# The order of gelu and copy on ScalarE in the units of a mixture of experts

## The chip, the cores and the metric

The kernel runs on one core of a Trainium2 chip. The metric is the device time of one execution in microseconds. The time of before is the median of three runs; one more execution was taken by the hardware profiler, and all rows below are of that one.

## What is computed

One layer of cross attention followed by a mixture-of-experts feed-forward, on 1024 tokens of width 128. The change touches only the experts. Cut to what matters:

```python
logits = flat @ router_w.T + router_b            # 8 experts, the best 2 count
topk_vals, topk_idx = lax.top_k(logits, 2)
topk_w = softmax(topk_vals)
for e in range(8):
    cw = sum(where(topk_idx == e, topk_w, 0.0), axis=-1)
    y = gelu(flat @ w1[e].T + b1[e], approximate=False)   # 128 -> 512
    y = y @ w2[e].T + b2[e]                                # 512 -> 128
    out = out + y * cw[:, None]
```

Every expert is computed for all tokens and weighted by its gate.

## The kernel before

All engines run programs written out by hand, tied by counting semaphores. Each 32-bit product is made of three products of fp32r numbers: every operand is kept as a high part (hi, a rounded copy) and a low part (lo, the full value minus hi), and hi x hi, hi x lo and lo x hi are summed in PSUM (SPLIT, L56).

The tokens are two chunks of 512 (CH). A unit u is one expert on one chunk: place(u) is expert u % 8, chunk u // 8, so there are 16 units. The 512 inner features are four quarters f of 128. What a unit does:

- up(u), TensorE, L850: four times three products 128x512 into the PSUM bank Hb[f] (S). It waits for gelu_done of the unit before, which frees the bank, and counts w1_done.
- gelus(u), ScalarE, L576 to L586: for each quarter the gelu with its bias, from Hb[f] to Hf[:, f] (it lies in V), at L582, then the hi copy of Hf[:, f] into Hs (it lies in QK), at L586. The gelu waits for w1_done and for h_lo of the same quarter of the unit before, which frees Hf[:, f]. The copy waits for gelu_done of its own gelu. The copy counts h_hi.
- hidden(u), VectorE, L1208: for each quarter lo = Hf - hi (lo_part, L935), counting h_lo.
- down(u), TensorE, L863: four times three products into Yb[u % 2] (Tb), each quarter waiting for its h_lo. It counts w2_done.
- gated(u), VectorE, L1215: (Yb + b2) times the gate (L1222), and the sum into acc (L1228).

TensorE's order is up(0), then for each u: up(u + 1), some extra work, down(u). VectorE's is hidden(0), the first chunk's gates (L1150 to L1158), then for each u: hidden(u + 1), gated(u), some extra work. The extra work of VectorE makes the second chunk's input out of the attention's output: after gated(2) come attended(2), split_lo(12) and input_statistics(2), after gated(3) split_lo(13) and experts_input(2) (L950), and TensorE's input_transposed(1) (L766 to L770) waits for that between up(5) and down(4). TensorE's gates_transposed(0) (L784 to L787) waits for the first gates between up(0) and up(1). ScalarE rounds some weights (split_hi, L519) between units 0, 2 and 3, and copies the second chunk's input behind unit 5.

The last unit's down is made in two halves of 256 tokens (last_down, L885 to L893). The first waits for h_lo quarter by quarter; the second waits for gated(14), counted by y_part. VectorE ends with last_gated (L1235 to L1245), statistics and the output. VectorE executes in its written order, so gated(14) stands behind hidden(15).

SP's queue loads the gates broadcast over the partitions (L251), and has no wait for ScalarE's semaphores of this part. GpSimd makes the lo parts of the weights (L351) and the powers for the norms (L359).

Of the kernel before, what the change touches and what calls it, by code (L numbers as in the profile page):

```python
# [41 lines left out]
FC = FF // P  # L42
# [16 lines left out]
def build(nc, x, ctx_t, wq, wk, wv, wout, rows, columns, w1_t, w2_t, out):  # L59
    stack = ExitStack()  # L60
    with stack:
# [133 lines left out]
        def place(u):  # L195
            return u % E, u // E
# [17 lines left out]
        def _(sp):  # L214
# [44 lines left out]
            for n, (ts, _) in enumerate(ENDS):  # L259
                sp.wait_ge(res_ok, n + 1)  # L260
                sp.dma_start(out[:, ts[0]:ts[-1] + 1, :], y_att[:, ts[0]:ts[-1] + 1, :]).then_inc(store, 16)
# [4 lines left out]
        def _(pool):  # L266
# [140 lines left out]
            for n, (ts, _) in enumerate(ENDS):  # L407
                power(ts, NORMS + 2 * len(GROUPS) + n + 1)
# [3 lines left out]
        def _(act):  # L412
# [162 lines left out]

            def gelus(u):  # L576

                for f in range(FC):
                    act.wait_ge(w1_done, FC * u + f + 1)
                    if u:  # L580
                        act.wait_ge(h_lo, FC * (u - 1) + f + 1)
                    act.activation(Hf[:, f, :], Hb[f], ACT.Gelu, bias=b1_sb[:, place(u)[0] * FC + f:place(u)[0] * FC + f + 1]).then_inc(gelu_done, 1)  # L582
                    if f == 0 and u > 1:
                        act.wait_ge(w2_done, u - 1)
                    act.wait_ge(gelu_done, FC * u + f + 1)
                    act.activation(Hs[:, 0, (u % 2) * FC + f, :], Hf[:, f, :], ACT.Copy).then_inc(h_hi, 1)  # L586

            for u in range(UNITS_E):
                gelus(u)
                if u == 0:  # L590
                    split_hi(10, 11)
                elif u == 2:
                    split_hi(12, 13)
                elif u == 3:
                    split_hi(14, 15)
                elif u == 5:
                    input_transposed(1, Rb)
# [749 lines left out]
```

## Time and profile before

| what | value |
|---|---|
| median of three runs | 318.47 us (316.94 to 318.61) |
| the profiled execution | 319.19 us |
| its span | 317.2 us |
| mean granted clock of TensorE | 0.961 |
| TensorE busy | 288.8 us, 91% |
| ScalarE busy | 223.7 us, 71% |
| VectorE busy | 229.0 us, 72% |
| gelu L582 | 64 of 676 ns |
| copy L586 | 64 of 632 ns |

The span is the time between the first and the last instruction of the profiled execution; 2.0 us of its time lie around it. Engines are PE (TensorE), DVE (VectorE), ACT (ScalarE), POOL (GpSimd); PEld is TensorE's load of weights. In a line of the timeline stand start, duration (of all that it merges), engine, line, operation, tiles, count, and in brackets the idle time of the engine before it with what ended it. PEclk is the granted clock as a share of 2.4 GHz; 0.50 is 1.2 GHz. Matmuls are pipelined, so a listed duration is longer than the distance to the next.

### The profile page before, as it was taken

The page shows a single profiled execution, that of the slowest core. Times are in us where ns is not written, and L with a number is a line of the kernel's source. Part 1 is how long each engine was busy: PE and PEld are TensorE (multiplying, and loading weights), DVE is VectorE, ACT ScalarE, POOL GpSimd, SP SyncE. Part 2 cuts the span into 40 slices and gives each one's busy share as a digit, 9 for nine tenths or more (in the row PEclk, how much of TensorE's full clock was granted, in tenths as well). Part 3 has the DMA queues.
Part 4 walks back from the last instruction along what each step waited for, and adds up shares of the span by engine and source line. Part 5 has one row for each costly group of instructions (what it writes and reads, how often), then busy time and mean ns, then how long its engine had stood idle before and what let it go on. Part 6 is the DMA issues. An engine that isn't in the chain of part 4 may idle for free.

```text
span 317.2 us, 5954 instructions
## 1 busy us (share of the span) xinstructions
PE 288.8 (91%) x1940; PEld 232.6 (73%) x1940; DVE 229.0 (72%) x581; ACT 223.7 (71%) x573; POOL 120.1 (38%) x215
## 2 busy tenths in 40 slices
PE   6689999999999999999999959829997998999991
PEld 5687977878777877887887735718785886888881
DVE  2898697868468674677747496466789588789786
ACT  3657677867578775687749596557899577989960
POOL 2696395534235332444334679430404310010001
PEclk9959999999999999999999998977999899999997
DMA  7900500000000000000000221401120110211220
GB/s 229 397 12 1 200 2 2 0 2 2 0 0 0 0 0 0 0 0 0 0 0 2 66 68 51 149 0 68 36 67 33 33 33 2 95 39 38 66 66 33
DMA packets 7763, 14.23 MB, mean 45 GB/s; under 512 B 944, under 2 KB 1968, under 8 KB 7744
## 3 DMA queue, kind: packets, MB, share of 16 engines
q1 hardware_dynamic: 7456, 13.67, 13.1%
q10 hardware_dynamic: 288, 0.32, 0.4%
q8 instruction: 10, 0.16, 0.2%
q14 instruction: 9, 0.07, 0.1%
HBM read 13.43 MB, written 0.56 MB: 44 GB/s over the span
## 4 chain that ended last, share of the span: by engine, by line
PE 67%; DVE 16%; ACT 8%; POOL 4%; issue 3%; DMA 1%; SPq 1%; DVEq 0%; POOLq 0%
PE Rb L606 18%; PE S L606 11%; PE Tb L873 10%; PE Ob L659 8%; PE Tb L646 8%; PE S L634 6%; DVE QK L935 3%; ACT V L582 2%; ACT Pr L456 2%; POOL Pr L313 2%; DVE big L935 2%; ACT QK L586 1%; PE Ob L606 1%; DVE tmp L1222 1%; DMA V<-in_wq 1%
## 5 line engine op out<-in xcount | busy, mean ns | idle before, releaser
L313 POOL TENSOR_SCALAR Pr<-Pr,rden 128x256 f32<-128x256 f32 x128 | 58.9, 479 | 89.9 <-DVE rden L1034 89.9
L456 ACT ACTIVATE Pr<-S,nm 128x256 f32<-128x256 f32 x128 | 58.8, 479 | 0.0
L582 ACT ACTIVATE V<-S,cols_sb 128x512 f32<-128x512 f32 x64 | 43.2, 676 | 17.7 <-PE S L606 17.7
L935 DVE TENSOR_TENSOR QK<-V,QK 128x512 fp32r<-128x512 f32 x64 | 42.5, 688 | 14.6 <-ACT QK L586 14.6
L606 PE MATMUL S<-xn2T,big 128*128 128x512 f32 x192 | 48.4, 403 | 0.0
L873 PE MATMUL Tb<-QK,big 128*128 128x512 f32 x180 | 45.5, 404 | 0.0
L606 PEld LDWEIGHTS S<-xn2T,big 128*128 128x128 f32 x192 | 37.4, 196 | 8.0
L586 ACT ACTIVATE QK<-V 128x512 fp32r<-128x512 f32 x64 | 40.5, 632 | 2.9
L1022 DVE TENSOR_REDUCE mx<-S 128x4 f32<-128x1024 f32 x32 | 39.1, 1222 | 2.2 <-PE S L634 0.8
L873 PEld LDWEIGHTS Tb<-QK,big 128*128 128x128 f32 x180 | 34.6, 194 | 7.4
L646 PE MATMUL Tb<-ident,Pr 128*128 128x128 f32 x256 | 34.3, 278 | 3.6 <-POOL Pr L313 3.5
L359 POOL TENSOR_TENSOR rstd<-ve,mhalf 128x2 f32<-128x2 f32 (+1 forms) x9 | 8.7, 970 | 76.0 <-DVE ve L945 76.0
L659 PE MATMUL Ob<-PT,V 128*64 128x256 f32 x256 | 35.3, 397 | 0.0
L646 PEld LDWEIGHTS Tb<-ident,Pr 128*128 128x128 f32 x256 | 29.5, 143 | 7.6 <-POOL Pr L313 5.2
L935 DVE TENSOR_TENSOR QK<-Rb,QK 128x512 fp32r<-128x512 f32 x24 | 16.6, 691 | 24.4 <-ACT QK L445 24.4
L634 PEld LDWEIGHTS S<-QK 64*128 64x128 f32 x384 | 25.3, 189 | 11.0 <-issue 7.5
L634 PE MATMUL S<-QK 64*128 64x256 f32 x384 | 31.9, 300 | 0.3 <-DVE QK L935 0.3
L606 PE MATMUL Rb<-big 128*128 x216 | 32.1, 293 | 0.0
L606 PEld LDWEIGHTS Rb<-big 128*128 128x128 f32 x216 | 27.2, 189 | 3.2 <-ACT yT L568 1.2
L456 ACT ACTIVATION_READ_ACCUMULATOR Pr<-S,nm 128x1 f32 x128 | 27.4, 214 | 0.0
L606 PE MATMUL Rb<-big,ctxV 128*128 128x512 f32 x90 | 24.8, 411 | 1.5 <-DVE QK L935 1.5
L1044 DVE COPY PT<-Tb 128x512 f32<-128x512 f32 x28 | 19.2, 686 | 6.9 <-PE Tb L646 6.9
(161 smaller groups left out, 415.8 us busy)
## 6 DMA issues: line engine op xcount, KB each, us to landing
Wraw<-in_w_t SPq DMA_DIRECT2D x16, 256.0 KB, 3.0
Pr<-cw_scratch SPq DMA_DIRECT2D x16, 256.0 KB, 3.1
Wraw<-in_wv SPq DMA_DIRECT2D x2, 512.0 KB, 7.9
PT<-in_wk SPq DMA_DIRECT2D x1, 768.0 KB, 6.2
acc<-in_wout SPq DMA_DIRECT2D x1, 512.0 KB, 9.2
V<-in_wq SPq DMA_DIRECT2D x1, 384.0 KB, 4.7
x_sb<-in_x SPq DMA_DIRECT2D x1, 384.0 KB, 6.6
yT<-in_ctx_t SPq DMA_DIRECT2D x1, 384.0 KB, 7.6
```

The source lines that it names most:

```text
L313: last = pool.tensor_scalar(Pr[:, p % 2, h, q, :], Pr[:, p % 2, h, q, :], rden[:, p % 4, h * QT + q:h * QT + q + 1], 1.0, ALU.mult, ALU.mult)
L456: last = act.activation(Pr[:, p % 2, h, q, :], S[:, p % 2, h, q * M:(q + 1) * M], ACT.Exp, bias=nm[:, p % 4, i:i + 1], scale=SCALE, accum_ ...
L582: act.activation(Hf[:, f, :], Hb[f], ACT.Gelu, bias=b1_sb[:, place(u)[0] * FC + f:place(u)[0] * FC + f + 1]).then_inc(gelu_done, 1)
L586: act.activation(Hs[:, 0, (u % 2) * FC + f, :], Hf[:, f, :], ACT.Copy).then_inc(h_hi, 1)
L606: last = pe.matmul(dst, a, b_, start=n == 0, stop=n == len(steps) - 1)
L634: last = pe.matmul(S[:, p % 2, h, q * M:(q + 1) * M], QK[rows, i, p, q * P:(q + 1) * P], QK[rows, j, p, N:N + M], start=n == 0, stop=n == ...
L646: last = pe.transpose(Tb[:, h, k * N + q * P:k * N + (q + 1) * P], Pr[:, p % 2, h, q, k * P:(k + 1) * P], ident[:, :])
L659: last = pe.matmul(Ob[h * DH:(h + 1) * DH, 0:N], V[:, k, head * DH:(head + 1) * DH], PT[:, p % 2, h, k * N:(k + 1) * N], start=k == 0, sto ...
L873: last = pe.matmul(Yb[u % 2], Ws[:, e, 1, x_, f * P:(f + 1) * P], Hs[:, y_, (u % 2) * FC + f, :], start=f == 0 and n == 0, stop=f == FC - ...
L935: return dve.tensor_tensor(dst, full, hi.bitcast(F32), ALU.subtract)
L1022: dve.tensor_reduce(mx[:, p % 4, :], S[:, p % 2, :, :].rearrange("p h (t m) -> p (h t) m", m=M), AX.X, ALU.max, negate=True).then_inc(mx_o ...
L1044: dve.tensor_copy(PT[:, p % 2, 0, :], Tb[:, 0, :]).then_inc(pt_sb, 1)
```

## The change

Only gelus(u) changes. Its loop body is cut into gelu(f) and high(f), each with the waits that it had, and they are issued in the order gelu 0, gelu 1, copy 0, gelu 2, copy 1, gelu 3, copy 2, copy 3. All tiles, semaphores and their counts stay as they are.

```diff
             def gelus(u):
 
-                for f in range(FC):
+                def gelu(f):
                     act.wait_ge(w1_done, FC * u + f + 1)
                     if u:
                         act.wait_ge(h_lo, FC * (u - 1) + f + 1)
                     act.activation(Hf[:, f, :], Hb[f], ACT.Gelu, bias=b1_sb[:, place(u)[0] * FC + f:place(u)[0] * FC + f + 1]).then_inc(gelu_done, 1)
+
+                def high(f):
                     if f == 0 and u > 1:
                         act.wait_ge(w2_done, u - 1)
                     act.wait_ge(gelu_done, FC * u + f + 1)
                     act.activation(Hs[:, 0, (u % 2) * FC + f, :], Hf[:, f, :], ACT.Copy).then_inc(h_hi, 1)
+
+                gelu(0)
+                for f in range(1, FC):
+                    gelu(f)
+                    high(f - 1)
+                high(FC - 1)
```

## Rows read from the trace of the kernel before

**Rows 1.** The page: busy time of the engines.
```profile
PE 288.8 (91%) x1940; PEld 232.6 (73%) x1940; DVE 229.0 (72%) x581; ACT 223.7 (71%) x573; POOL 120.1 (38%) x215
```

**Rows 2.** The waits, 196 to 317 us: waiter, releaser, total us, times, longest.
```profile
DVE QK L935 <- ACT QK L586: 14.6, 28, 0.8
...
PE Ob L787 <- DVE cw L1158: 6.6, 2, 5.7
```

**Rows 3.** The chain that ended last: start us, us, what.
```profile
244.18 4.33 PE Tb L873 x12
...
298.24 2.72 PE Tb L873 x12
```

**Rows 4.** The timeline of the last unit, ScalarE.
```profile
301.68 0.69 ACT L582 ACTIVATE V<-S,cols_sb 128x512 f32<-128x512 f32 x1 [0.30 <-PE S L606]
...
302.46 0.63 ACT L586 ACTIVATE QK<-V 128x512 fp32r<-128x512 f32 x1
...
303.00 0.67 ACT L582 ACTIVATE V<-S,cols_sb 128x512 f32<-128x512 f32 x1
...
306.19 0.63 ACT L586 ACTIVATE QK<-V 128x512 fp32r<-128x512 f32 x1
```

**Rows 5.** The timeline of ScalarE in the attention, an Exp and what follows it.
```profile
179.63 0.47 ACT L456 ACTIVATE Pr<-S,nm 128x256 f32<-128x256 f32 x1
179.98 0.20 ACT L456 ACTIVATION_READ_ACCUMULATOR Pr<-S,nm 128x1 f32 x1
```

**Rows 6.** The timeline of unit 0 and the first gates.
```profile
204.68 0.69 ACT L582 ACTIVATE V<-S,cols_sb 128x512 f32<-128x512 f32 x1 [1.57 <-PE S L606]
...
209.12 0.63 ACT L586 ACTIVATE QK<-V 128x512 fp32r<-128x512 f32 x1
...
209.78 0.69 DVE L935 TENSOR_TENSOR QK<-V,QK 128x512 fp32r<-128x512 f32 x1 [0.54 <-ACT QK L586]
...
212.38 1.02 PE L787 MATMUL Ob<-ident,cw 128*8 128x128 f32 x4 [5.69 <-DVE cw L1158]
```

**Rows 7.** The timeline from unit 3 to the second chunk's input.
```profile
228.66 0.69 ACT L582 ACTIVATE V<-S,cols_sb 128x512 f32<-128x512 f32 x1 [0.98 <-PE S L606]
...
233.83 0.69 DVE L935 TENSOR_TENSOR QK<-V,QK 128x512 fp32r<-128x512 f32 x1 [0.55 <-ACT QK L586]
...
238.47 2.49 DVE L935 TENSOR_TENSOR QK<-V,QK 128x512 fp32r<-128x512 f32 x4
...
242.87 0.60 DVE L950 TENSOR_SCALAR xn<-xn,mv,rstd 128x128 f32<-128x128 f32 x2
...
243.52 0.66 PE L770 MATMUL Rb<-ident,xn 128*128 128x128 f32 x4 [1.98 <-DVE xn L950]
```

**Rows 8.** The timeline of the end, VectorE and TensorE's weight loads.
```profile
306.01 1.25 PEld L893 LDWEIGHTS Tb<-QK,big 128*128 128x128 f32 x9
...
306.85 0.69 DVE L935 TENSOR_TENSOR QK<-V,QK 128x512 fp32r<-128x512 f32 x1 [0.55 <-ACT QK L586]
307.46 0.74 DVE L1222 SCALAR_TENSOR_TENSOR tmp<-Tb,cols_sb,Pr 128x512 f32<-128x512 f32 x1
307.60 0.42 PEld L893 LDWEIGHTS Tb<-QK,big 128*128 128x128 f32 x3 [0.33 <-DVE QK L935]
...
308.26 1.49 PEld L893 LDWEIGHTS Tb<-QK,big 128*128 128x128 f32 x12 [0.25 <-DVE tmp L1222]
...
310.06 0.48 DVE L1241 SCALAR_TENSOR_TENSOR tmp<-Tb,cols_sb,Pr 128x256 f32<-128x256 f32 x1
```

**Rows 9.** Stretches of the windows view: busy PE, PEld, DVE, ACT, POOL; then PEclk, DMA.
```profile
214.00:216.00 2.00, 2.00 (x6) 1.56 (x5) 1.24 (x5) 1.25 (x3) 0.00 (x0) 0.50 0.04 8
216.00:218.00 2.00, 2.00 (x7) 1.57 (x7) 1.31 (x2) 1.94 (x5) 0.00 (x0) 0.66 0.43 150
...
245.00:246.00 1.00, 1.00 (x3) 0.75 (x3) 0.87 (x2) 0.85 (x2) 1.00 (x1) 0.50 0.00 0
...
264.00:265.00 1.00, 0.55 (x5) 0.48 (x6) 0.96 (x5) 0.97 (x3) 0.00 (x0) 1.00 0.00 0
```

## The prediction

> **What bounds the kernel now.** I read the engines' shares first, then who waited for whom in the experts' part, then the chain that ended last, and last the timeline at the three places where that chain leaves TensorE. TensorE is busy 91% of the span [rows 1]. In the experts' part its long waits are few: for the gates (cw, made by VectorE) twice, 6.6 us in all and 5.7 of it the first time [rows 2], and 2.0 us for the second chunk's normalized input (xn, also VectorE) [rows 7]. VectorE waited 28 times, 14.6 us in all, for ScalarE's copies [rows 2]. So the question is which of these 28 waits ends on the path to TensorE.
>
> In the middle of the part the chain is made of TensorE alone: twelve products take 2.72 us, so a unit (12 of up, 12 of down) takes 5.44 us [rows 3]. ScalarE in such a unit: gelu begins at 301.68 after 0.30 us of waiting for TensorE, its copy at 302.46, the next gelu at 303.00, the last copy at 306.19 [rows 4]. From a copy's start to the next gelu's start are 0.54 us, less than the 0.63 us that the copy lasts: neighbours that don't depend on each other overlap by 0.09 to 0.10 us. From a gelu's start to its own copy's are 0.70 us in the later pairs (303.00 to 306.19 is 3.19 = 3 x 0.70 + 2 x 0.54): that copy waits for the gelu's 0.67 us and a semaphore. ScalarE thus fills 5.14 of 5.44 us and is not the bound. VectorE's second halves (lo) are made as each copy ends, and TensorE reads them a unit later. In a steady unit an earlier copy is worth nothing, since TensorE's 5.44 us cover it.
>
> **The change, part by part.** Nothing is added or removed: 64 gelus, 64 copies, the same waits. Each gelu but a unit's first moves ahead of the copy of the quarter before.
>
> *Price of a gelu followed by something that doesn't need it.* No row of before shows it. Nearest are the Exps of the attention, which have a bias from SBUF as the gelu does: one lasts 0.47 us, and what follows it on ScalarE begins 0.35 us later, so the overlap is 0.12 [rows 5]. The copy overlaps by 0.09. I take 0.10: gelu to next start 0.67 - 0.10 = 0.57 us. Bounds: 0.53 (as good as a copy), and 0.70 (no overlap at all, as now). The Trainium skill (ScalarE: Activation LUTs, What ACT_TABLE_LOAD costs) speaks for a smaller gain: an ACTIVATE with a pointer bias lasts about 280 ns + 0.833 ns per element, one without 186 ns + 0.833 ns, and neighbours overlap by 93 ns. For 512 elements that is an estimated 0.61 us from gelu to next and 0.52 from copy to next, and each of the three gains below would be 0.09 us smaller, their sum 1.0 us. Its overlap agrees with the rows; its duration for the gelu, an estimated 0.71 us, doesn't. The rows show 0.67 us for this very gelu, so the sum goes by 0.57.
>
> *What holds the next gelu.* Gelu 1 stands directly behind gelu 0 and waits for TensorE's second quarter, a quarter of 2.72 = 0.68 us after the first. So the unit runs: gelu 0 at 0, gelu 1 at 0.68, copy 0 at 1.25, gelu 2 at 1.79, copy 1 at 2.36, gelu 3 at 2.90, copy 2 at 3.47, copy 3 at 4.01. Copy 0 comes some 0.5 us later than now, copy 3 earlier: 4.51 now (301.68 to 306.19). Behind the waiting gelu 1 on ScalarE stands copy 0, and for it waits lo 0 on VectorE; nobody is held by it: even in the last unit lo 0 would end at 301.68 + 1.25 + 0.66 + 0.69 = 304.28, and its product's weights are loaded from 306.01 [rows 8].
> VectorE's lo 3 follows lo 2 closest 0.60 us apart (four in 2.49 us, the last 0.69) [rows 7]. Lo 2 can begin at copy 2's end, 3.47 + 0.66 = 4.13, lo 3 at 4.73 (copy 3's end, 4.67, is earlier). Now lo 3 begins at 306.85 - 301.68 = 5.17 [rows 4, 8]. **Lo 3 gains 0.44 us** in a full-clock unit.
>
> *Place A, the first unit.* Gelu 0 at 204.68, copy 3 at 209.12, lo 3 at 209.78, then only small VectorE work for the gates, then TensorE's transposes at 212.38 after 5.69 us idle [rows 6]. New: lo 3 at 204.68 + 4.73 = 209.41. Gain 0.37 us, and TensorE starts up(1) that much sooner. At the restart it has half its clock: the stretch from 214 is at 0.50 (1.2 GHz), 216 to 218 at 0.66, and then full [rows 9]. If the clock returns a fixed time after the restart all 0.37 is kept; if it returns at the same moment, about half. I take 0.37, lower bound 0.18.
>
> *Place B, unit 3.* Gelu 0 at 228.66, lo 3 at 233.83. From there to the normalizing at 242.87 twelve lines of VectorE's timeline have no idle time, and TensorE's transposes wait for it until 243.52, 1.98 us idle [rows 7]. New: lo 3 at 228.66 + 4.73 = 233.39, gain 0.44 us; this stall shrinks to 1.54. What else that stretch needs is early: the copies of unit 4 end by about 238.8 where the last lo wants them near 239.8, and the rstd of GpSimd lies three microseconds ahead of its use. The stall remains, so all 0.44 counts.
>
> *Place C, the end.* Lo 3 of the last unit at 306.85, gated(14) at 307.46, and TensorE's last quarter waits for lo 3 at 307.60, its second half for gated(14) at 308.26; the last VectorE pair runs back to back up to 310.06 [rows 8]. New: lo 3 at 306.41, ended 307.10, before TensorE is through with its first nine loads (306.01 + 1.25, about 307.27); gated(14) at 307.02, the second half at 307.82. Everything to the store comes 0.44 us sooner.
>
> Elsewhere VectorE, having got its copy earlier, waits longer for TensorE: nothing. The sum is 0.37 + 0.44 + 0.44 = 1.25 us; by the bounds 0 (gelu to next 0.70: copy 3 comes when it does now) to 1.6 (0.53 at each place). The profiled execution took 319.19 us, 0.72 more than the median of 318.47; it would become 317.9, and the median 317.2. Half a per cent is 1.6 us, about what a measurement of this kernel can tell from no change.
>
> **The rivals.**
> 1. *The clock doesn't fall behind stall B.* After its 1.98 us stall TensorE's clock went to half (0.50 in the stretch from 245), and the next twelve products lasted 4.33 us by the chain where they take 2.72 at full clock [rows 3, 9]. Some 1.6 us hang on whether a stall of 1.54 us still brings it down. For it: the wait of 6.6 - 5.7 = 0.9 us ahead of the second gates [rows 2] left the clock full (the stretch from 264) [rows 9], and the three runs lie in two places, 316.94 and about 318.5, as far apart as this stretch is worth. Against: 1.5 us is nearer to the stall that did it. Time: 317.2 - 1.6 = 315.6.
> 2. *Little comes.* The overlap isn't there, or the half-clock stretch behind place A eats its gain and a run more with the clock down behind B covers the rest: 318.0 to 318.5. Against the missing overlap speaks that both other kinds of neighbours show it [rows 4, 5].
> 3. *ScalarE becomes the bound, slower.* If a gelu with a foreign copy behind it cost more than now, ScalarE's unit would grow. It has 0.30 us to spare, 0.08 for each of four pairs: from 0.70 + 0.08 = 0.78 us for gelu to next it decides, and TensorE's up waits for gelus. At 0.82 each of some 11 steady units (5 to 15) would be 4 x 0.04 = 0.16 us longer, 1.8 us, and copy 3 would come 4 x 0.12 = 0.5 us later at A, B and C, another 1.4: 318.5 + 3.2 = 321.7. Its mark would be that ScalarE has no idle time left ahead of gelu 0. Against it: the engine alternates gelu and copy already, and every neighbour measured begins before the one ahead of it has ended.
>
> **How the numbers follow.** The forecast, 317.2, has 0.46, with a spread of its own of 0.6 us, since the clock's stretches elsewhere vary too; rival 1 0.29; rival 2 0.20; rival 3 0.05. Faster by over 0.5% means under 316.9: all of rival 1 and about a quarter of the forecast, 0.29 + 0.12 = 0.41. Slower by over 0.5%: 0.05. The same: 0.54. Range: from rival 1 with its spread, 315.4, to rival 2's middle, 318.3; outside lie rival 3, half of rival 2 and a little of rival 1, together under 0.2. The likeliest sign is faster in all but rival 3, but its size is under what can be told.
>
> **What would show it.** Right: in each full-clock unit gelu 1 begins 0.68 us after gelu 0; gelu to the next start 0.57; copy 3 starts 4.0 us after gelu 0; ScalarE's idle ahead of gelu 0 grows from 0.30 to about 0.8 us; TensorE's wait for cw falls from 5.7 to about 5.3 and for xn from 2.0 to 1.5; its wait ahead of the last quarter of the last product (0.33) is gone; steady units still 5.44 us. Wrong: gelu to next 0.70, or a wait for xn that stays at 2.0, or a unit in which TensorE waits for h_lo or gelu_done. The clock rows just behind the transposes of chunk 1 tell rival 1 from the forecast.

## The result, and the profile after

The changed kernel took 316.38 us in the median of 20 runs (314.3 to 318.13), the kernel before 318.54 us in 20 (316.79 to 322.37). The ratio of the two is 0.9936, with a 95% interval of 0.9916 to 0.9956: 2.0 us or 0.64% faster, a little over the half per cent that the prediction set as the mark, and 0.8 us under its 317.2. The profiled execution took 317.36 us (span 315.4) after 319.19 (span 317.2).

On the page of the changed kernel the two groups of ScalarE stand like this (line, engine, operation, tiles, count; busy us, mean ns of one; idle before, releaser). The helpers' lines have moved: what was L606 is L614, L770 is L778, L787 is L795, L873 is L881, L935 is L943, L950 is L958, L1222 is L1230, L893 is L901.

```profile
L582 ACT ACTIVATE V<-S,cols_sb 128x512 f32<-128x512 f32 x64 | 43.7, 687 | 23.2 <-PE S L614 23.2
...
L588 ACT ACTIVATE QK<-V 128x512 fp32r<-128x512 f32 x64 | 38.4, 629 | 0.0
```

ScalarE does the same work and waits longer for TensorE: 23.2 us where it waited 17.7. The last unit of the changed kernel in the timeline, ScalarE and then what follows from it, answers to [rows 4, 8]:

```profile
300.31 1.37 ACT L582 ACTIVATE V<-S,cols_sb 128x512 f32<-128x512 f32 x2 [0.84 <-PE S L614]
...
301.57 0.62 ACT L588 ACTIVATE QK<-V 128x512 fp32r<-128x512 f32 x1
...
302.09 0.68 ACT L582 ACTIVATE V<-S,cols_sb 128x512 f32<-128x512 f32 x1
...
302.66 0.62 ACT L588 ACTIVATE QK<-V 128x512 fp32r<-128x512 f32 x1
...
303.18 0.69 ACT L582 ACTIVATE V<-S,cols_sb 128x512 f32<-128x512 f32 x1
...
303.75 1.16 ACT L588 ACTIVATE QK<-V 128x512 fp32r<-128x512 f32 x2
304.42 1.29 DVE L943 TENSOR_TENSOR QK<-V,QK 128x512 fp32r<-128x512 f32 x2 [0.40 <-ACT QK L588]
304.64 1.61 PEld L901 LDWEIGHTS Tb<-QK,big 128*128 128x128 f32 x12
...
305.63 0.74 DVE L1230 SCALAR_TENSOR_TENSOR tmp<-Tb,cols_sb,Pr 128x512 f32<-128x512 f32 x1
...
306.43 1.49 PEld L901 LDWEIGHTS Tb<-QK,big 128*128 128x128 f32 x12 [0.17 <-DVE tmp L1230]
```

From a gelu's start to the next copy's are now 0.57 us (302.09 to 302.66) where they were 0.70; from copy to gelu 0.52. The two gelus at the front take 1.37 us together and come 0.68 apart. Copy 3 begins at 303.75 + 1.16 - 0.63 = 304.28, 3.97 us after gelu 0 where it was 4.51. TensorE's twelve weight loads for the first half of the last down run through in 1.61 us: the wait of 0.33 us ahead of its last quarter is gone. The 0.84 us in brackets is ScalarE's new idle time ahead of gelu 0; it was 0.30.

TensorE's waits in the experts' part after the change (waiter, releaser, total us, times, longest) answer to [rows 2]:

```profile
PE Ob L795 <- DVE cw L1166: 6.1, 2, 5.3
PE Rb L778 <- DVE xn L958: 1.5, 1, 1.5
...
PE Ob L614 <- DVE xn2T L943: 0.2, 1, 0.2
```

The longest wait of the first line fell from 5.7 to 5.3 us, the second line from 2.0 to 1.5; the third is new. Steady units still take 5.44 us, within 0.01. And the clock behind the second chunk's transposes, which begin at 243.44, is full where [rows 9] had 0.50 (busy PE, PEld, DVE, ACT, POOL; then PEclk, DMA):

```profile
244.00:247.00 3.00, 3.00 (x15) 2.45 (x15) 1.84 (x4) 1.50 (x3) 3.00 (x2) 1.00 0.02 8
```

To compare executions whose beginnings differ, I cut the experts' part at five events that every profile shows: gelu 0 of unit 0, the first gates' transposes, the second chunk's transposes, the second gates' transposes, and the last VectorE instruction. Each number is a difference of two starts in a timeline, in us; the last column is TensorE's idle time just ahead of the second chunk's transposes. A fill is a number of small products that nobody reads, put on TensorE in such an idle time.

| profile | gelu 0 to gates 1 | gates 1 to chunk 2 | chunk 2 to gates 2 | gates 2 to last | stall at chunk 2 |
|---|---|---|---|---|---|
| before | 7.70 | 31.14 | 20.93 | 50.04 | 1.98 |
| after | 7.32 | 30.51 | 19.69 | 49.53 | 1.52 |
| e1 before again | 7.70 | 30.19 | 20.91 | 49.99 | 1.98 |
| e2 only unit 0 | 7.31 | 30.47 | 20.92 | 49.98 | 1.99 |
| e3 only unit 3 | 7.70 | 30.26 | 19.61 | 49.98 | 1.53 |
| e4 only unit 15 | 7.70 | 30.39 | 20.95 | 49.54 | 1.98 |
| e5 the other units | 7.70 | 30.12 | 20.87 | 49.99 | 1.97 |
| e9 all but unit 3 | 7.31 | 30.40 | 20.85 | 49.57 | 1.98 |
| e10 change again | 7.31 | 29.93 | 19.65 | 49.53 | 1.52 |
| e11 before, fill 2 | 7.71 | 30.14 | 19.71 | 49.98 | 1.54 |
| e6 before, fill 8 | 7.70 | 30.30 | 19.76 | 49.98 | 0.19 |
| e7 change, fill 6 | 7.31 | 29.92 | 19.68 | 49.53 | 0.18 |
| e12 change, fill 20 ahead of gates 1 | 7.32 | 28.36 | 19.64 | 49.53 | 1.53 |
| e8 both fills | 7.31 | 28.35 | 19.66 | 49.53 | 0.18 |

Columns 1 and 4 have two values each (within 0.06), 0.39 and 0.46 us apart, and only the order in unit 0 or in unit 15 chooses between them. Column 3 has two groups, 20.85 to 20.95 and 19.61 to 19.76, and the order alone doesn't choose: e11 and e6 are in the lower one with the old order in all units. Column 2 ends behind the second chunk's stall, so the shorter stall of unit 3's order shortens it too (by 0.45 us). What else it spreads by, up to 1 us with the same stall ahead of gates 1, goes with the time from TensorE's restart to the end of its half clock: the granted clock is back at 1.00 about 5.0 us after the restart in before and 2.9 us after it in e5, and their columns 2, 31.14 and 30.12, differ by half of that.

### The profile page after: what moved, and what is told of

The parts are those of the page before. It is cut to its first block, busy times and chain, and to the rows that moved or that the text cites. A ratio compares the mean times of both kernels' runs of the same rounds, so it can differ in the third digit from the quotient of the medians.

```text
span 315.4 us, 5954 instructions
## 1 busy us (share of the span) xinstructions
PE 287.2 (91%) x1940; PEld 231.4 (73%) x1940; DVE 229.0 (73%) x581; ACT 218.4 (69%) x573; POOL 120.7 (38%) x215
## 4 chain that ended last, share of the span: by engine, by line
PE 66%; DVE 17%; ACT 7%; POOL 4%; issue 3%; DMA 1%; SPq 1%; DVEq 0%; POOLq 0%; ACTq 0%
PE Rb L614 18%; PE S L614 10%; PE Ob L667 9%; PE Tb L881 9%; PE Tb L654 8%; PE S L642 7%; DVE QK L943 4%; ACT Pr L456 2%; POOL Pr L313 2%; DVE big L943 2%; ACT V L582 2%; DVE tmp L1230 1%; DVE acc L1236 1%; PE Ob L614 1%; ACT QK L588 1%
## 5 line engine op out<-in xcount | busy, mean ns | idle before, releaser
L582 ACT ACTIVATE V<-S,cols_sb 128x512 f32<-128x512 f32 x64 | 43.7, 687 | 23.2 <-PE S L614 23.2
L943 DVE TENSOR_TENSOR QK<-V,QK 128x512 fp32r<-128x512 f32 x64 | 42.5, 697 | 11.2 <-ACT QK L588 10.9
L614 PE MATMUL S<-xn2T,big 128*128 128x512 f32 x192 | 48.2, 401 | 0.0
L881 PE MATMUL Tb<-QK,big 128*128 128x512 f32 x180 | 43.9, 393 | 0.0
L614 PEld LDWEIGHTS S<-xn2T,big 128*128 128x128 f32 x192 | 37.3, 195 | 7.9
L881 PEld LDWEIGHTS Tb<-QK,big 128*128 128x128 f32 x180 | 33.4, 188 | 7.0
L588 ACT ACTIVATE QK<-V 128x512 fp32r<-128x512 f32 x64 | 38.4, 629 | 0.0
L943 DVE TENSOR_TENSOR QK<-Rb,QK 128x512 fp32r<-128x512 f32 x24 | 16.6, 691 | 24.4 <-ACT QK L445 24.4
L614 PE MATMUL Rb<-big 128*128 x216 | 32.1, 293 | 0.0
L614 PEld LDWEIGHTS Rb<-big 128*128 128x128 f32 x216 | 27.2, 189 | 3.2 <-ACT yT L568 1.2
L614 PE MATMUL Rb<-big,ctxV 128*128 128x512 f32 x90 | 25.2, 415 | 1.5 <-DVE QK L943 1.5
```

The source lines that it names most:

```text
L614: last = pe.matmul(dst, a, b_, start=n == 0, stop=n == len(steps) - 1)
L881: last = pe.matmul(Yb[u % 2], Ws[:, e, 1, x_, f * P:(f + 1) * P], Hs[:, y_, (u % 2) * FC + f, :], start=f == 0 and n == 0, stop=f == FC - ...
L943: return dve.tensor_tensor(dst, full, hi.bitcast(F32), ALU.subtract)
```

## The experiments

Theory: three places gain by the earlier last copy, and behind one of them, the stall at the second chunk, TensorE keeps its clock because the stall is shorter. Rivals: the surplus over 1.25 us comes in small amounts from all units, or it is noise, or the clock follows from the new order in another way than by the stall's length.

**e1, the kernel before, no edit.**

> The kernel before, unchanged, for the spread of its runs and their granted clocks. Both theories: ratio 1.000 within 0.3%. If half-clock stretches of TensorE make the spread, runs with a higher mean granted clock are shorter: one stretch of 3.4 us less at 0.50 raises the mean clock by about 0.005 and takes about 1.6 us off. If the spread has another cause, clock and time don't go together.

Ratio 0.9975 (0.9947 to 1.0002): a ratio from 12 runs is off by up to 0.3%, so the finer steps below are read from the table. The clock explains the spread in part only: among the runs of before with a mean clock of 0.973 to 0.978 times go from 316.3 to 320.6 us, and their mean is 317.9 (57 runs), against 319.1 below 0.965 (28 runs) and 316.6 above 0.978 (5 runs). Higher clock goes with shorter time, but something else moves them as well.

**e2, the new order in unit 0 alone.** The edit to the changed kernel; e3 to e5 and e9 have other conditions in the same place.

```diff
+                if not (u == 0):
+                    for f in range(FC):
+                        gelu(f)
+                        high(f)
+                    return
                 gelu(0)
                 for f in range(1, FC):
```

> New order in unit 0 alone. Theory (three places gain, the rest is cover): TensorE's idle time ahead of the first gates' transposes falls from 5.69 to about 5.30 us, the stall ahead of the second chunk's transposes stays at 1.98, the end from the last up to the last VectorE instruction stays at 13.92 us; time lower by 0.2 to 0.4 us, hard to tell from none. Rival (the gain comes from all units by small amounts): the stall falls by less than 0.2 us and nothing can be told.

Ratio 0.9967 (0.9933 to 1.0002). Its timeline at the first gates:

```profile
210.80 1.01 PE L800 MATMUL Ob<-ident,cw 128*8 128x128 f32 x4 [5.29 <-DVE cw L1171]
```

The stall is 5.29 us, the other places stand as before. The stall at place A is shorter by 0.39 us, close to the predicted 0.37; how much of that survives is answered further down.

**e3, unit 3 alone.**

```diff
+                if not (u == 3):
```

> New order in unit 3 alone. Theory: the stall ahead of the second chunk's transposes falls from 1.98 to about 1.5 us, the other two places stay. If the shorter stall also keeps the clock up more often, the time falls by more than the 0.45 us: some 0.8 to 1.5 us in the median. If the clock theory is wrong: by 0.45 us only.

Ratio 0.9933 (0.9902 to 0.9964): within the intervals, this one unit alone can't be told from the whole change. Its timeline at the second chunk, and the window behind it:

```profile
242.31 0.66 PE L783 MATMUL Rb<-ident,xn 128*128 128x128 f32 x4 [1.53 <-DVE xn L963]
```

```profile
243.00:246.00 3.00, 3.00 (x14) 2.44 (x13) 2.38 (x4) 1.85 (x4) 3.00 (x3) 1.00 0.00 1
```

The stall is 0.45 us shorter, the clock stays at 1.00, and the stretch to the second gates takes 19.61 us where e1, e2, e4 and e5 take 20.87 to 20.95.

**e4, the last unit alone.**

```diff
+                if not (u == UNITS_E - 1):
```

> New order in the last unit alone. Theory: from the start of the last up's weight loads to the start of the last VectorE instruction 13.92 us become about 13.5; stalls at the first gates and at the second chunk stay at 5.7 and 2.0 us; time lower by about 0.4 us. Rival (the end hangs on another wait): 13.9 stays.

Ratio 1.0000 (0.9969 to 1.0032), too coarse for 0.46 us of 318. The timeline shows it: last up's loads at 297.92, last VectorE instruction at 311.37, 13.45 us where it was 13.92.

```profile
303.36 1.61 PEld L906 LDWEIGHTS Tb<-QK,big 128*128 128x128 f32 x12
```

The loads run through, without the wait of [rows 8].

**e5, all units but 0, 3 and 15.**

```diff
+                if not (u not in (0, 3, UNITS_E - 1)):
```

> New order in all units but 0, 3 and 15. Theory: nothing at the three places (5.7, 2.0, 13.9 us) and steady units at 5.44 us; time equal within 0.3%. Rival (steady units gain by a lighter ScalarE): lower by over 1 us.

Ratio 1.0015 (0.998 to 1.0051). Thirteen of sixteen units have the new order and nothing is gained but some 0.05 us in column 3: TensorE's wait ahead of the second gates went from 0.91 to 0.84. The rival that all units gain by small amounts falls.

**e6, the kernel before with eight small products in the stall at the second chunk.** They multiply the identity by itself into the bank that the transposes are going to fill; nobody reads them. The trace has two records for each of them.

```diff
                 elif u == 4:
+                    pe.wait_ge(x1_ok, len(GROUPS))
+                    keep_busy(8)
                     input_transposed(1, Rb)
```

> The kernel before, with eight small products on TensorE in the stall ahead of the second chunk's transposes, into a bank that is free there; they wait for x1_ok and are worked off before xn arrives, so no wait gets shorter. Clock theory: no half clock behind that stall any more, and 0.8 to 1.6 us less in the median, though nothing of ScalarE's order is changed. Rival (the clock behind that stall has no part in the gain): equal within 0.2%.

Ratio 0.9969 (0.9935 to 1.0003), which alone can't be told from none. In the profile the transposes still wait for xn until 242.19, but TensorE was idle for 0.19 us only:

```profile
240.05 1.95 PE L681 MATMUL Rb<-ident 128*128 128x128 f32 x16
242.19 0.66 PE L770 MATMUL Rb<-ident,xn 128*128 128x128 f32 x4 [0.19 <-DVE xn L952]
242.60 3.00 PE L873 MATMUL Tb<-QK,big 128*128 128x512 f32 x12
```

The clock stays full and column 3 is 19.76 where e1 has 20.91, with ScalarE's order of before in every unit. So 1.15 us of this column hang on the clock alone, and 1.20 by e11 below.

**e7, the changed kernel with six of them.**

```diff
+                    pe.wait_ge(x1_ok, len(GROUPS))
+                    keep_busy(6)
                     input_transposed(1, Rb)
```

> The changed kernel with six such small products in the same stall, now 1.5 us long. Clock theory: if the shorter stall still loses the clock in part of the runs, 0.2 to 0.8 us less than the changed kernel, and against before 0.990 to 0.993. If the change already keeps the clock in all runs: the ratio of the change itself, 0.9936.

Ratio 0.9915 (0.9882 to 0.9948). In the table it can't be told from e10, the change without them (19.68 against 19.65, 0.9916). The changed kernel had no clock left to save there.

**e9, the change in all units but 3.**

```diff
+                if not (u != 3):
```

> The change in every unit but 3. Clock theory: the stall ahead of the second chunk's transposes is back at 1.98 us and a half-clock stretch lies behind it again, so of the change's 2 us only what the first and the last unit bring is left: ratio 0.997 to 0.999. Rival (the surplus over 1.25 us comes from elsewhere or from noise): the ratio falls short of the change's 0.9936 by the 0.44 us of unit 3 alone, 0.995.

Ratio 0.9963 (0.9939 to 0.9988), between the two expectations, so the ratio doesn't decide; the profile does.

```profile
242.02 0.81 PE L783 MATMUL Rb<-ident,xn 128*128 128x128 f32 x4 [1.98 <-DVE xn L963]
```

```profile
243.00:246.00 3.00, 3.00 (x9) 2.31 (x8) 1.37 (x3) 0.96 (x2) 3.00 (x3) 0.53 0.00 0
```

The stall is back at 1.98 us, the clock is at 0.53 behind it, and column 3 back at 20.85.

**e10, the change again.** No edit to the changed kernel.

> The changed kernel once more, for a second profile and a second ratio. Both: ratio 0.991 to 0.996. Clock theory: with the stall at 1.5 us no half clock behind it in this profile either. If a stretch of half clock is there, the 1.5 us stall loses the clock in a part of the runs.

Ratio 0.9916 (0.9885 to 0.9947), 315.36 us in the median of 11. Stall 1.52 us, full clock again.

**e11, the kernel before with two small products.**

```diff
+                    pe.wait_ge(x1_ok, len(GROUPS))
+                    keep_busy(2)
                     input_transposed(1, Rb)
```

> The kernel before with only two small products at the start of that stall, some 0.45 us of work, so that about 1.5 us of idle time are left, as in the changed kernel, and with ScalarE's order of before. If the length of TensorE's idle time decides: no half-clock stretch behind it, as in the changed kernel, ratio about 0.995 to 0.997. If it doesn't: a half-clock stretch as before and ratio 1.000.

Ratio 0.9976 (0.9946 to 1.0007), which alone can't be told from none. The profile:

```profile
239.74 0.60 PE L681 MATMUL Rb<-ident 128*128 128x128 f32 x4
241.88 0.66 PE L770 MATMUL Rb<-ident,xn 128*128 128x128 f32 x4 [1.54 <-DVE xn L952]
242.30 2.99 PE L873 MATMUL Tb<-QK,big 128*128 128x512 f32 x12
```

```profile
243.00:246.00 3.00, 3.00 (x14) 2.47 (x14) 1.85 (x4) 1.22 (x3) 3.00 (x3) 1.00 0.00 0
```

xn comes as late as before, only TensorE's idle time is cut to 1.54 us, and the clock stays. So at this stall it is the length of the idle time that counts, and not how it was cut.

**e12, the changed kernel with 20 small products ahead of the first gates.**

```diff
             up(0)
+            pe.wait_ge(lg_ok, 1)
+            for _ in range(20):
+                pe.matmul(Ob[:, 0:P], ident[:, :], ident[:, :], start=True, stop=True)
             gates_transposed(0)
```

> The changed kernel with the 20 small products in the stall ahead of the first gates only. Clock theory: the up behind it at full clock, and some 1.5 us off the changed kernel, ratio 0.987 to 0.990; behind the 1.5 us stall at the second chunk full clock too. Rival (that stall's clock costs nothing): 0.9936.

Ratio 0.9874 (0.9837 to 0.9912, 6 runs). The up behind the stall, in e12 and its window:

```profile
206.32 4.62 PE L910 MATMUL Ob<-ident 128*128 128x128 f32 x40
211.78 0.60 PE L795 MATMUL Ob<-ident,cw 128*8 128x128 f32 x4 [0.84 <-DVE cw L1169]
212.14 3.00 PE L614 MATMUL S<-xn2T,big 128*128 128x512 f32 x12
```

```profile
212.00:214.00 2.00, 2.00 (x12) 1.67 (x10) 1.55 (x5) 0.88 (x2) 0.00 (x0) 1.00 0.03 5
```

The twelve products last 3.00 us in the listing where they last 5.00 in the timeline of before; column 2 falls to 28.36 from 29.92 to 30.51 in the changed kernel's three profiles without this fill (after, e7, e10).

**e8, both fills.**

```diff
+            for _ in range(20):
+                pe.matmul(Ob[:, 0:P], ident[:, :], ident[:, :], start=True, stop=True)
...
+                    keep_busy(6)
```

> As the one before, and 20 small products in the 5.3 us stall ahead of the first gates' transposes. Clock theory: the first up behind that stall runs at full clock (2.7 us rather than about 4.7) and the whole is shorter by a further 1.5 to 2 us, ratio about 0.985. Rival (the half clock behind that stall is no loss, since other work covers it): no further gain.

Ratio 0.9863 (0.9812 to 0.9915, 6 runs), 314.12 us. Against e12 no difference can be told, as e7 would have it. These two are the fastest versions that were run.

## Why the prediction was right, and where it was not

The direction was right and the time inside the range; the size was put under the half per cent as the likelier case (0.54 against 0.41), and it lies a little over it. That the median came within 0.8 us of 317.2 is in part luck: below, one term turns out too large by 0.2 us, and one that was put at nothing brought 1.2.

**The price of a gelu followed by something independent** was 0.57 us, and it is 0.57. From the last unit of the changed kernel: gelu 1 comes 0.68 us after gelu 0, copy 3 3.97 us after it (4.01 predicted), lo 3 at 304.42 + 1.29 - 0.69 = 305.02, 4.71 us after (4.73). The Trainium skill's rule (ScalarE: Activation LUTs, What ACT_TABLE_LOAD costs), an estimated 0.61 us here, would have been 0.04 too long; the overlap of neighbours that it states, 93 ns, is near the 0.11 measured here (0.63 - 0.52).

**Place A** was put at 0.37 us, with 0.18 as the lower bound. The stall shrank by 0.39 (7.70 to 7.31, e2), but only half of it survives the half clock behind it, so the bound was right and the term was mis-sized. This can be read from pairs of profiles in which the full clock returns at the same moment. First gelu 0 of units 0 and 3 and the window with the return of e1, then the same of e10:

```profile
204.51 0.69 ACT L582 ACTIVATE V<-S,cols_sb 128x512 f32<-128x512 f32 x1 [1.57 <-PE S L606]
...
227.54 0.69 ACT L582 ACTIVATE V<-S,cols_sb 128x512 f32<-128x512 f32 x1 [0.98 <-PE S L606]
```

```profile
215.00:216.00 1.00, 1.00 (x5) 0.78 (x5) 0.18 (x2) 0.97 (x3) 0.00 (x0) 0.89 0.00 0
```

```profile
203.93 1.38 ACT L582 ACTIVATE V<-S,cols_sb 128x512 f32<-128x512 f32 x2 [1.57 <-PE S L614]
...
226.76 1.37 ACT L582 ACTIVATE V<-S,cols_sb 128x512 f32<-128x512 f32 x2 [1.52 <-PE S L614]
```

```profile
214.00:215.00 1.00, 1.00 (x4) 0.76 (x4) 0.14 (x1) 0.43 (x2) 0.00 (x0) 0.69 0.01 2
```

A window at 0.89 is half clock for its first 0.22 us, one at 0.69 for its first 0.62. So the full clock returns 10.71 us after gelu 0 of unit 0 in e1 and 10.69 in e10. From gelu 0 of unit 0 to gelu 0 of unit 3 are 23.03 us in e1 and 22.83 in e10: a gain of 0.20. The pair e6 and e2, with the return at 10.91 and 10.89, has 23.14 and 22.91: 0.23. When the restart comes sooner and the clock's return doesn't, the 0.39 us won are added to the stretch at half clock, in which TensorE does half the work.

**Place B**'s stall was to become 1.54 us and is 1.52 (e3 1.53).
**Place C** was put at 0.44 and is 0.46 (49.99 to 49.53, e4).
Nothing elsewhere: 0.05 us was missed at the second gates (e5). **The end on ScalarE** of the third rival did not show; its idle time rose to 0.84.

**The step that failed** is the choice between the forecast and the first rival: that behind a stall of 1.54 us the clock would still fall, because 1.5 is nearer to 1.98 than to 0.9. It had no row between those two stalls, and took the nearer. In six profiles with a stall of 1.97 to 1.99 us the clock fell each time, in five with 1.52 to 1.54 us it never did (after, e3, e10, e12 and, with the old order, e11). The rival was the truth, and its price of 1.6 us was too high for the kernel: column 3 shows 1.24 (20.93 to 19.69), of which 0.05 is e5's. The products themselves won about 1.6, and a part was given back at the second chunk's logits. First before, then after:

```profile
248.35 2.91 PE L606 MATMUL S<-xn2T,big 128*128 128x512 f32 x12
251.10 1.40 PE L606 MATMUL Ob<-rw_s,xn2T 128*128 128x8 f32 x12
```

```profile
246.70 2.88 PE L614 MATMUL S<-xn2T,big 128*128 128x512 f32 x12
249.77 1.47 PE L614 MATMUL Ob<-rw_s,xn2T 128*128 128x8 f32 x12 [0.19 <-DVE xn2T L943]
```

Counted from the second chunk's transposes (243.52 and 243.44), the next up begins 4.83 us behind them before and 3.26 after, 1.57 sooner; the logits begin 7.58 and 6.33 us behind them, only 1.25 sooner. TensorE now gets to the logits before xn2T is there and waits for VectorE; in before that wait did not exist. The prediction took the difference of two lines of the chain, 4.33 and 2.72, as if nothing else stood behind it.

The sum by the profiles is 0.2 + 0.46 + 0.46 + 0.05 + 1.2 = 2.4 us, and the four columns of e1 and e10 together differ by 2.37. The two measured ratios say 2.0 (1.4 to 2.7) and 2.7 (1.7 to 3.7) us. The median lay inside the range since the range took the rival in.

## What to carry to other kernels

Where an in-order engine makes a result and then at once reads it back, put one independent instruction between them; count the gain only where the last of the chain is waited for, here in 3 units of 16. When a change shortens a stall of TensorE, look at the clock behind the stall: the shorter stall may be worth more than its own length. The same clock can be had by filling the stall with unused products: at the second chunk two small ones kept it (e11), and ahead of the first gates a fill on top of the change took another 1.6 us off column 2 (e10 to e12). That fill was not run without the change. Before pricing a faster stretch, ask what its next step waits for.

## What was not expected of the hardware

TensorE's clock told two stalls apart that differ by 0.45 us, 1.98 and 1.53 us, without an exception in eleven profiles. The half clock did not set in at a fixed distance: in the six profiles with the longer stall it began 0.03 (e5) to 1.14 us (before) after the transposes. A stall with 0.19 or 0.18 us of idle time left (e6, e7, e8) did no better than one with 1.5. What the chip does between 1.54 and 1.97 us of idle time at this stall was not tried.

The length of a stall is not all that counts, though. In the last batch of the attention TensorE waits for GpSimd for 2.44 us, longer than at the second chunk. All fourteen profiles have this stall, at 2.44 to 2.46 us. Behind it the clock fell in five (before, after, e2, e3, e12) and not in the other nine, among them e1, the very kernel of before, and e6, whose code is the same up to there. First the wait and a window of before, then of e6:

```profile
188.61 1.09 PE L646 MATMUL Tb<-ident,Pr 128*128 128x128 f32 x8 [2.44 <-POOL Pr L313]
```

```profile
189.00:192.00 3.00, 2.92 (x18) 1.30 (x16) 2.42 (x15) 2.75 (x8) 1.90 (x5) 0.67 0.08 31
```

```profile
188.69 1.10 PE L646 MATMUL Tb<-ident,Pr 128*128 128x128 f32 x8 [2.45 <-POOL Pr L313]
```

```profile
189.00:192.00 3.00, 2.18 (x18) 1.22 (x15) 2.76 (x16) 2.75 (x9) 1.82 (x5) 1.00 0.07 27
```

So something besides the length of a stall decides there, and it may play a part at the second chunk too; no run varied it, and what it is stays open. A bound found at one stall shouldn't be carried to another, and eleven profiles can't exclude that the 1.98 us stall keeps its clock, or the 1.53 us one loses it, in some run. Five of the runs of before counted under e1 had a mean clock above 0.978, more than the 0.977 of the profiles of e6 and e11, which have 3.4 us less of half clock than e1's profile (0.975); where those runs kept the clock isn't on record. Why runs of one kernel with the same mean clock differ by up to 3 us stays open; the profiles' gelu 0 of unit 0 comes anywhere between 202.79 and 205.61 us after the span's start, so part of it lies ahead of the experts.
